# Edge sums of a graph layer: each product made as two, over stationary columns 0 to 63 and 64 to 96

### Which function is being tuned?

```python
sums = jax.ops.segment_sum(edge_attr, col, num_segments=n)      # 106250 x 96 -> 6250 x 96
cnt = jax.ops.segment_sum(jnp.ones((edge_attr.shape[0], 1)), col, num_segments=n)
e_aggr = sums / jnp.maximum(cnt, 1.0)
h = jnp.concatenate([x, e_aggr, u[batch]], axis=1) @ W1 + b1    # 6250 x 256
mu, var = jnp.mean(h, axis=0), jnp.mean((h - mu) ** 2, axis=0)
h = jax.nn.relu((h - mu) * jax.lax.rsqrt(var + 1e-5) * gamma + beta)
x = layernorm(x + (h @ W2 + b2))
```

### What does the change do?

Each product of the edge sums is issued as two: one with the stationary columns 0 to 63, whose result goes to partitions 0 to 63 of the bank, and one with columns 64 to 96, to partitions 64 to 96. Both stream the same 88 columns. The columns of the array and the PSUM partitions of the two don't overlap. The accumulation over the four slots, the waits and the single signal behind a group are as before.

```diff
+HALVES = [(0, 64), (64, R)]
...
                 pe.wait_ge(s_oh, b * GPB + j + 1)
                 pe.wait_ge(s_acc, b * GPB + earlier_user(j) + 1 + GPB)
-                sum_group(seg[bank_of(j)][0:R, 0:WM], ring_s[j],
-                          [onehot[:, j, s * W:s * W + WM] for s in range(SLOTS)], s_seg)
+                for s in range(SLOTS):
+                    streamed = onehot[:, j, s * W:s * W + WM]
+                    for a, z in HALVES:
+                        ins = pe.matmul(seg[bank_of(j)][a:z, 0:WM], ring_s[j][s][:, a:z], streamed,
+                                        start=s == 0, stop=s == SLOTS - 1)
+                ins.then_inc(s_seg, 1)
```

### Where does the old version spend its time?

One profiled execution on the slowest core, in us unless ns is written; L12 is line 12 of the kernel. 1 busy time (PEld: TensorE's weight loads), 2 busy tenths in 40 slices (PEclk: granted clock), 3 DMA queues, 4 the chain that ended last, 5 costly groups with the idle time before them and its releaser, 6 DMA issues.

```text
span 247.0 us, 6951 instructions
## 1 busy us (share of the span) xinstructions
PE 230.3 (93%) x2014; PEld 192.6 (78%) x2015; DVE 170.8 (69%) x648; ACT 79.8 (32%) x224; POOL 50.2 (20%) x51
## 2 busy tenths in 40 slices
PE   5699999999999999999999999999999988899970
PEld 1599977969969689697895977959879674499870
DVE  2777684967849768498585984957849743677773
ACT  2000404312343123331331314312343132589971
POOL 8400401204004030040210401204003040014551
PEclk9779999999999999999999999999999999999997
DMA  5999894994948949679497694985949100003333
GB/s 134 363 347 361 261 323 145 324 299 140 327 167 271 313 135 334 211 218 329 134 313 270 179 312 152 324 297 154 319 158 290 52 5 7 0 0 127 127 130 136
DMA packets 34107, 52.41 MB, mean 212 GB/s; under 512 B 1742, under 2 KB 29256, under 8 KB 34096
## 3 DMA queue, kind: packets, MB, share of 16 engines
q1 hardware_dynamic: 33222, 51.72, 64.6%
q10 hardware_dynamic: 874, 0.55, 0.8%
HBM read 49.07 MB, written 3.20 MB: 212 GB/s over the span
## 4 chain that ended last, share of the span: by engine, by line
PE 65%; DVE 17%; issue 8%; DVEq 3%; ACT 3%; DMA 2%; ACTq 0%
PE seg L538 45%; PE ps_h L592 9%; PE seg L698 6%; DVE meanT L842 5%; PE ps_h L587 4%; DVE onehot L738 4%; DVE acc L866 2%; DMA D<-in_dst_rows 2%; DVEq L856 2%; ACT ring L500 1%; DVEq L866 1%; DVE ring L995 1%; ACT ring L508 1%; DVE stats L849 1%; DVE inv_rows L835 1%
## 5 line engine op out<-in xcount | busy, mean ns | idle before, releaser
L538 PEld LDWEIGHTS seg<-onehot,ring 128*97 128x97 f32 x1664 | 150.1, 168 | 14.1 <-issue 8.8
L538 PE MATMUL seg<-onehot,ring 128*97 128x88 f32 x1664 | 152.3, 252 | 1.1 <-DVE acc L866 0.4
L738 DVE TENSOR_TENSOR onehot<-iota,dloc 128x160 f32<-128x160 f32 x212 | 78.0, 370 | 3.5 <-issue 2.6
L866 DVE TENSOR_TENSOR acc<-acc,seg 97x40 f32 x208 | 39.4, 189 | 49.5 <-PE seg L538 48.5
L401 POOL TENSOR_TENSOR x_mid<-x_blk,x_mean 128x512 f32<-128x512 f32 x12 | 12.5, 1041 | 162.5 <-ACT x_junk L444 162.5
L451 ACT ACTIVATE hT<-ps_h,hb 128x512 f32 (+1 forms) x24 | 16.5, 687 | 81.9 <-PE ps_h L592 81.9
L462 ACT ACTIVATE cnt_rows<-acc 1x512 f32 x33 | 20.7, 627 | 43.3 <-DVE acc L866 43.0
L592 PE MATMUL ps_h<-meanT,w1e 96*128 96x512 f32 x48 | 25.5, 617 | 1.2
L698 PE MATMUL seg<-w2c,ring 128*128 128x128 f32 (+1 forms) x196 | 24.3, 280 | 0.9 <-DVE ring L984 0.7
L698 PEld LDWEIGHTS seg<-w2c,ring 128*128 128x128 f32 (+1 forms) x196 | 22.6, 191 | 2.8 <-issue 2.7
L587 PE MATMUL ps_h<-xT,w1x 128*128 128x512 f32 x44 | 23.3, 610 | 0.0
(11 more groups left out here) (97 smaller groups left out, 83.2 us busy)
## 6 DMA issues: line engine op xcount, KB each, us to landing
ring<-in_edge SPq DMA_DIRECT2D x37, 776.0 KB, 4.6
ring<-in_edge SPq DMA_DIRECT2D x12, 970.0 KB, 5.3
x_blk<-in_x SPq DMA_DIRECT2D x12, 256.0 KB, 4.6
out<-xc SPq DMA_DIRECT2D x12, 256.0 KB, 2.0
xT<-in_xt SPq DMA_DIRECT2D x11, 256.0 KB, 4.4
D<-in_dst_rows SPq DMA_DIRECT2D x1, 416.0 KB
dcols<-in_dst_cols SPq DMA_DIRECT2D x1, 374.0 KB, 7.6
xT_end<-in_xt SPq DMA_DIRECT2D x1, 309.0 KB
```

The source lines that it names most:

```text
L538: ins = pe.matmul(ps, rows[s], onehots[s], start=s == 0, stop=s == SLOTS - 1)
L738: dve.tensor_tensor(dest, nodes, where, ALU.is_equal).then_inc(s_oh, 1)
L866: ins = dve.tensor_tensor(window, window, seg[bank_of(j)][0:R, 0:W], ALU.add)
```

### How long did it take before?

| | |
|---|---|
| time, median of 3 runs | 248.9 us (247.85 to 249.23) |
| profiled execution | 248.81 us |
| its span in the profile | 247.0 us |
| TensorE matmul busy | 230.3 us (93%), 2014 instructions |
| TensorE weight load busy | 192.6 us (78%), 2015 instructions |
| VectorE busy | 170.8 us (69%) |
| ScalarE busy | 79.8 us (32%) |
| moved by DMA | 52.41 MB, mean 212 GB/s |
| chain that ended last | PE 65%, of which the edge sums 45% of the span |

### Did it help?

Run time went up by 1.3%.

The kernel takes 252.3 us after the change (median of 4, 251.07 to 253.34) against 248.42 us of the kernel before beside it (247.85 to 249.23). The ratio is 1.0131, 95% interval 1.0083 to 1.0179: slower by 1.3%. The profiled execution took 252.86 us with a span of 251.1 us, 4.1 us over the span of before.

What follows compares the result with a forecast made beforehand. The prediction took TensorE to bound the edge sums, 1664 matmuls at 86 ns making 143 of 247.0 us. An estimated 3 ns more per pair added 5 us, giving 254 us, range 236 to 355.

Steps and rivals of the forecast that it cites:

- the term that made up the forecast: In the edge sums: an estimated 3 ns more per pair for second load and issue, 1664 x 3 ns = 5 us.
- The two halves of the array work side by side: In the edge sums: both halves at work at once, each streaming 75 ns; no row showed it, and all hung on it.
- the prediction's own case of one after the other: In the edge sums: the halves' matmuls run serially, 105 to 143 us more, 354 to 392 us; chance about one in four.
- A pair keeps its 86 ns and gains about 3 ns: In the edge sums: a pair stays near 86 ns plus 3 ns, adding 5 us, 254 us; called the likeliest case.
- two bounds near the 86 ns: Per edge-sum matmul: streaming 88 columns takes 75 ns with some 11 ns fixed; loading 97 columns takes about 72 ns.
- TensorE sets the pace of the edge sums: Through the edge sums: TensorE bounds, busy 29.79 of 30 us, against VectorE's 22.07 and a DMA share of 0.76.
- The strongest way to the other side: In the edge sums: long weight load bounds, halves run side by side, pair 78 ns, 13 us saved, 236 us; faster 0.31.
- Vector work, its waits and the stages behind the sums are untouched: Beside and behind the edge sums: the change leaves vector work, its waits and later stages (some 45 us) as they were.

### Why was the prediction right in its direction, and which steps failed?

It forecast 254 us in a range of 236 to 355 us; the kernel took 252.3 us against 248.42 us, so direction and size are near. The way there was another one, and the nearness of the number is luck: the term that made up the forecast had the wrong sign, and two losses that it didn't have took its place.

- *The two halves of the array work side by side (one in four was given to the contrary).* Right. With both products sent to the same half, matmuls followed each other at 76 ns and the kernel took 355.45 us; with the change as it is they follow at about 40 ns. The Trainium skill, "TensorE: Matmul & The Clock Gate", Part 3 on packing small matmuls, says that matmuls in different tiles of the array run at the same time; these traces agree for products of 64 and 33 columns in fp32. The range ended at 355 us, although the prediction's own case of one after the other reached from 354 to 392 us; it would have cut off most of it.
- *A pair keeps its 86 ns and gains about 3 ns for the second load and issue, so that 1664 pairs add 5 us.* Wrong, and this was the term of the sum. No row stood behind the 3 ns, and none of the traces shows them. A pair takes about 77 to 81 ns (109 matmuls in 4.22 us, 95 in 3.85 us), a group 0.62 to 0.65 us instead of 0.69 us. The prediction had two bounds near the 86 ns, streaming of 75 ns with 11 ns fixed and loading of 72 ns, and didn't tell them apart. Matmuls with the same 88 streamed columns but at most 64 loaded ones went at 76 ns one after the other, so some 10 of the 86 ns came with the 97 loaded columns and were not fixed. That the load set the pace of the whole product is inferred from this.
- *TensorE sets the pace of the edge sums, because it is busy 29.79 of 30 us, and VectorE has room with 22.07 us.* Wrong for most of a block, and this hid where the time is decided. Counted from the end of the hidden products, VectorE added group 2 at 4.96 us, group 10 at 10.09 us and group 11 at 11.03 us, the same before and after. With shorter one-hots the block period fell from 15.82 to 15.49 us with whole products and from 16.05 to 15.57 us with halves, so VectorE bounded both. In its part of the loop VectorE works or waits in order: one-hots, additions, statistics that wait for the hidden layer, and register loads. Some of it shows as idle time, 0.45 and 0.50 us in each block in both traces whatever TensorE's pace; that this idle time is the register loads in front of these additions is argued from the code. The strongest way to the other side was worked out as 236 us: its pair of 78 ns is what was measured, its 13 us never arrived, since the faster groups ended in waits for VectorE (1.1 us of idle time in front of the matmuls before, 9.5 us after).
- *Vector work, its waits and the stages behind the sums are untouched.* Wrong: in the profile the stage behind the loop grew by 2.7 us, and within the loop the hidden product of x and the group ahead of it by 0.23 us a block together.

The 4.1 us by which the profiled spans differ have two parts of about the same size, 2.3 us in the loop and 2.7 us behind it, less 1.0 us ahead of the loop that goes with a granted clock of 1.00 instead of 0.50 there. The main cause that an experiment isolates is the one in the loop: the gain of the groups lies beside the path, and a loss lies on it. In each block a serial piece runs from VectorE's addition of group 11 over the means, the two hidden products and the group between them; it grew from 4.79 to 5.02 us, 0.07 us by that group and 0.17 us by the hidden product of x (0.89 to 1.06 us), which uses the whole array behind products in halves. With groups 13 and 14 whole again and 15 of 17 groups still in halves, the period was 15.82 us as before the change, not 16.05 us. The same switch shows where no other engine has a part: four whole-array matmuls behind the last groups took 0.62 us in each of six traces where these groups were made of 64-column products, and 0.46 us in each of three where they were whole. The Trainium skill, "TensorEngine Tiling (Array Packing)", Key Properties, says that changing the tiling mode drains TensorE; the 0.17 us and 0.16 us agree with it, though no run here shows the drain itself. Ten periods are 2.3 us. The kernel's time with groups 13 and 14 whole was 251.58 us, which the noise doesn't part from the 252.3 us of the change; the profiled spans, 249.1 and 251.1 us, and the periods do.

The other part is measured, but no experiment isolates its cause: behind the loop TensorE stood still for 2.74 us instead of 1.42 us and ran at 0.50 of its clock for three microseconds then, 2.66 us in all. In the traces of the six kernels with halves side by side the standstill was 2.2 to 3.2 us, and the clock fell behind it each time (to means of 0.50 to 0.54 over the lowest three microseconds); with whole products it was 1.42 and 1.40 us, and with the pairs in one half of the array 1.50 us, and the clock stayed at 1.00. As the kernel with pairs in one half has the same number of instructions, their number alone is not the cause. In the kernel with groups 13 to 15 whole the standstill (2.50 us) came five matmuls later and was ended by no semaphore. That points to the fetch of instructions, and so do the transfers on the instruction queue: in all nine traces TensorE went on 1.4 to 1.6 us behind the end of such a transfer of 16 KB. Where the standstill was 1.4 to 1.5 us, the transfer had started 1.0 to 1.2 us ahead of it; where it was 2.2 to 3.2 us, the transfer started between 0.3 us ahead of it and 0.4 us behind its start. So the standstill is longer where the transfer starts later. What starts it later is open, and that TensorE waits for this transfer is read from the times, not tested. The Trainium skill, "Runtime: NRT & Kernel Launch", Instruction fetch mechanics, says that a taken branch whose target isn't in the window at hand forces a fetch before execution goes on; the place of the gap and the times of the transfers agree. Halves outside the loop alone, with the standstill at 2.36 us and the period at 15.82 us, took 249.53 us, which can't be told from the kernel before. So how much of the 3.9 us between the medians this part makes up is less sure than in the profiled pair.

The size near 254 us is thus no proof of the sum: 5 us more in the pairs were forecast, and instead the pairs got faster, while ten periods lost 2.3 us and the stage behind the loop 2.7 us.

### What carries over to other kernels?

An engine that is busy all the time need not set the pace: take the same event on the other engine in two neighbouring periods, count from a mark, and see whether it would move if this engine were faster. When a product is split over halves of the array, keep the products next to whole-array ones whole where they lie on the path, and measure where the switch goes: one group further, it cost as much in another place. Look at the gaps that no semaphore ended, at the instruction queue's transfers beside them and at the clock behind them whenever code or pace ahead of a branch changes.

### What did the runs show of the hardware beyond the expected?

- Two fp32 products of 64 and 33 stationary columns with 88 streamed ones take about 80 ns a pair in two halves of the array, hardly more than one of them alone (76 ns), and less than one whole product of 97 columns (86 ns).
- A whole-array product of 2 x 512 columns behind products in halves took 1.06 us instead of 0.89 us; a whole-array product behind whole ones in the same kernel 0.86 us. Four whole-array matmuls of 106 columns took 0.62 us behind 64-column products and 0.46 us behind whole ones.
- Behind the standstills of 1.40, 1.42 and 1.50 us in three traces TensorE's granted clock stayed at 1.00; behind those of 2.21 to 3.23 us in six traces it fell to 0.50, the 1.2 GHz level.
- In all nine traces TensorE went on behind the loop 1.4 to 1.6 us after the end of a 16 KB transfer on the instruction queue.
